# Attention block on eight cores: shorter runs of value products, later sums, a later GpSimd addition, a longer warm-up

## What was changed

TensorE's 16, 2 and 6 rounds of warm-up become 21, 3 and 9. VectorE adds the last tile of section 5 where TensorE did it (TENSOR_TILES[5] from 1 to 0). The second image's sums jobs of sections 5 and 6 move from local steps 18 and 26 to 19 and 27, where they stand behind the value products of two tiles. In the pairs of steps 48, 49 and 56, 57, which have no jobs, one tile's value products follow the scores of each step, instead of two tiles' after the odd one. GpSimd's addition of a section waits until VectorE has made all additions of the section before, and no longer only the first of them.

```diff
-WARM_UPS = {None: 16, ("mean",): 2}
+WARM_UPS, WARM_ROUNDS = {None: 21, ("mean",): 3}, 9
...
-GPS_TILES, TENSOR_TILES = 2, (0, 1, 0, 0, 0, 1, 0, 2)
+GPS_TILES, TENSOR_TILES = 2, (0, 1, 0, 0, 0, 0, 0, 2)
...
-    (14, ("out", 1, 0, 1)), (18, ("sums", 2)), (20, ("out", 0, 1, 1)), (22, ("out", 1, 1, 1)), (26, ("sums", 3)),
+    (14, ("out", 1, 0, 1)), (19, ("sums", 2)), (20, ("out", 0, 1, 1)), (22, ("out", 1, 1, 1)), (27, ("sums", 3)),
...
+LIGHT = (48, 56)
...
                             if S > 0 and h == 0:
-                                pool.wait_ge(added_v, ADDED[S - 1] + 1)
+                                pool.wait_ge(added_v, ADDED[S])
...
-                        nc.tensor.matmul(banks[j][:, :], rows[:, P * i:P * i + P], rows[:, 0:HALF], start=True, stop=True)
+                        nc.tensor.matmul(banks[j][:, :], rows[:, P * (i % MB):P * (i % MB) + P], rows[:, 0:HALF], start=True, stop=True)
...
-                    warm_up_rows(6)
+                    warm_up_rows(WARM_ROUNDS)
...
-                    if T >= LAST_STEP - 1:
+                    if T >= LAST_STEP - 1 or T // 2 * 2 in LIGHT:
                         values(T - 2)
                     elif T % 2 == 1 and T >= 3:
                         values(T - 3)
```

## What the kernel has to compute

```python
xn = _group_norm(x, gn_scale, gn_bias).reshape(B, Cc, N)      # 16 x 256 x 1024
q = jnp.einsum('oc,bcn->bon', wq, xn) + bq[None, :, None]
k = jnp.einsum('oc,bcn->bon', wk, xn) + bk[None, :, None]
v = jnp.einsum('oc,bcn->bon', wv, xn) + bv[None, :, None]
# 8 heads of 32 rows each
attn = jnp.einsum('bhcn,bhcm->bhnm', q, k) * (1.0 / jnp.sqrt(jnp.float32(d)))
attn = jax.nn.softmax(attn, axis=-1)
out = jnp.einsum('bhnm,bhcm->bhcn', attn, v).reshape(B, Cc, N)
out = jnp.einsum('oc,bcn->bon', wo, out) + bo[None, :, None]
return x + out.reshape(B, Cc, H, W)
```

## Where the time went without the edit

| | |
|---|---|
| median of 3 runs | 228.01 us (227.44 to 238.38) |
| profiled execution, its own time | 228.66 us |
| its span (core 7; the cores: 224.0 to 226.9) | 226.9 us |
| TensorE, VectorE, ScalarE, GpSimd busy | 93%, 84%, 72%, 28% |
| chain that ended last | TensorE 66%, VectorE 18%, issue 7% |
| mean granted clock, cores 2 and 7 | 0.992, 0.976 |

### One profiled run, no edit

How to read it: one execution, slowest core, us unless ns; L and a number is a source line. 1 busy time by engine, 2 the same in 40 slices (tenths; PEclk the granted TensorE clock), 3 DMA queues, 4 the chain that set the end, 5 groups by cost and what they waited for, 6 DMA issues and landing times.

```text
span 226.9 us, 3309 instructions; the slowest of 8 cores (224.0 to 226.9 us)
## 1 busy us (share of the span) xinstructions
PE 211.6 (93%) x1214; PEld 112.1 (49%) x1214; DVE 189.5 (84%) x220; ACT 163.4 (72%) x175; POOL 63.1 (28%) x31
## 2 busy tenths in 40 slices
PE   7799899999889999999999599999998999899991
PEld 7757785453355535553655135553653355344440
DVE  3485889999999969998999979987995599679661
ACT  2266389899948878998788739997777777777501
POOL 8517654100900082007100830026004400450000
PEclk9959999999999999999999969999999999999999
DMA  6934543232200030333000212341003000300112
GB/s 133 312 123 185 189 185 141 109 134 82 98 0 0 3 142 0 139 139 142 3 0 3 92 46 80 117 159 66 3 0 95 0 0 3 94 0 0 61 34 92
DMA packets 10260, 18.17 MB, mean 80 GB/s; under 512 B 1152, under 2 KB 2304, under 8 KB 10240
## 3 DMA queue, kind: packets, MB, share of 16 engines
q1 hardware_dynamic: 10096, 17.64, 22.6%
q10 hardware_dynamic: 144, 0.26, 0.4%
HBM read 3.22 MB, written 2.10 MB: 23 GB/s over the span
## 4 chain that ended last, share of the span: by engine, by line
PE 66%; DVE 18%; issue 7%; ACT 3%; DMA 3%; SPq 1%; POOL 0%; DVEq 0%; ACTq 0%; POOLq 0%
PE st L893 22%; PE po L908 20%; DVE acc_v L697 9%; PE pj L773 6%; PE pj L834 6%; DMA xs<-x 3%; PE pj L804 3%; PE st L834 2%; ACT probs L483 2%; DVE scaled L558 2%; PE pj L958 1%; PE po L804 1%; DVE gn L530 1%; DVE by_head L575 1%; PE pj L860 1%
## 5 line engine op out<-in xcount | busy, mean ns | idle before, releaser
L483 ACT ACTIVATE probs<-st,neg_bound 128x1024 f32<-128x1024 f32 x128 | 136.9, 1114 | 36.9 <-PE st L893 33.6
L697 DVE TENSOR_TENSOR acc_v<-acc_v,probs 128x2048 f32<-128x2048 f32 x36 | 84.3, 2342 | 1.0
L893 PE MATMUL st<-qs,ks 128*128 128x512 f32 x256 | 80.2, 426 | 3.7 <-ACT probs L483 2.9
L393 POOL TENSOR_TENSOR acc_g<-probs 128x1024 f32<-128x1024 f32 x16 | 44.1, 2780 | 123.7 <-ACT probs L483 106.9
L893 PEld LDWEIGHTS st<-qs,ks 128*128 128x128 f32 x256 | 42.8, 190 | 51.1 <-ACT probs L483 29.0
L908 PE MATMUL po<-probs,v 128*32 128x512 f32 x512 | 62.0, 600 | 0.0
L908 PEld LDWEIGHTS po<-probs,v 128*32 128x32 f32 x512 | 13.4, 109 | 31.3 <-issue 29.6
L697 DVE TENSOR_TENSOR acc_v<-acc_g,probs 128x2048 f32<-128x2048 f32 x8 | 18.3, 2284 | 0.0
L617 DVE STREAM_TRANSPOSE scratch<-pj 128x512 f32<-128x512 f32 x7 | 5.0, 711 | 10.2 <-PE pj L804 10.2
L669 DVE TENSOR_REDUCE norms<-pj 128x1 f32<-128x512 f32 x12 | 8.2, 685 | 3.3 <-PE pj L860 3.3
L412 ACT ACTIVATE part_h<-pj,vec 128x512 fp32r<-128x512 f32 x13 | 9.0, 690 | 2.0 <-PE pj L834 1.9
(11 more groups left out here) (141 smaller groups left out, 216.2 us busy)
## 6 DMA issues: line engine op xcount, KB each, us to landing
qs<-part_h SPq DMA_DIRECT2D x16, 256.0 KB, 2.5
ks<-part_h SPq DMA_DIRECT2D x12, 256.0 KB, 2.6
qs<-part_l SPq DMA_DIRECT2D x8, 256.0 KB, 2.4
ks<-part_l SPq DMA_DIRECT2D x6, 256.0 KB, 2.4
out<-xs SPq DMA_DIRECT2D x3, 512.0 KB, 4.3
xs<-x SPq DMA_DIRECT2D x4, 256.0 KB, 4.4
xs<-x SPq DMA_DIRECT2D x1, 1024.0 KB, 8.9
ks<-oh SPq DMA_DIRECT2D x4, 256.0 KB, 3.2
```

Source lines behind the costliest of these rows:

```text
L393: nc.gpsimd.tensor_tensor(acc_g[:, hs, :], probs[:, (T - 1) % RING, hs, :], probs[:, T % RING, hs, :], ALU.add).then_inc(added_g, 1)
L483: nc.scalar.activation(probs[:, T % RING, 2 * h:2 * h + 2, :], st[h][:, :, :], ACT.Exp, bias=neg_bound[:, g:g + 1], scale=SCALE).then_inc( ...
L697: nc.vector.tensor_tensor(acc_v[:, :, :], before[:, :, :], probs[:, T % RING, :, :], ALU.add).then_inc(added_v, 1)
L893: ins = nc.tensor.matmul(st[e][:, j, :], ks[0:K, g, 2 * e + j, P * m:P * m + P], qs[0:K, g, 2 * e + j, HALF * h:HALF * h + HALF], start=Tr ...
```

## Timing with the edit

The edit cost 2.7% of the run time.

The changed kernel took 233.93 us (median of 4 runs, 233.76 to 234.21), 1.0274 times the kernel before (95% interval 1.0246 to 1.0301). Some executions on this chip are disturbed and take 10 to 18 us more, which is why the 4 runs of before reach from 227.44 to 246.26 us; the ratios leave those out. The forecast range ended at 229.6 us.

The account below looks back on a forecast made before the run. TensorE was taken to set the pace nearly everywhere, with VectorE's late acc_v setting the end. The terms -3.3 - 0.6 + 3.0 = -0.9 us gave 227.1 us, range 224.3 to 229.6 us.

Parts of the forecast that it names:

- -3.3 us behind section 3: At 130 us: with GpSimd held, VectorE's last addition ends about 2.1 us earlier and the clock's fall largely goes; 3.3 us gained.
- -0.6 us in the prologue: From 12 to 16 us: longer warm-up keeps the clock, worth 1.4 us, less 0.8 us for the later first mean product.
- +3.0 us at the end: Last section: TensorE wants acc_v at 214.6 us, but it is complete at 217.5 us, so the end comes 3.0 us later.
- the chain from VectorE's additions over GpSimd to VectorE: Section 6's additions end near 199.3 us, GpSimd at 204.0, then VectorE's 13.5 us complete acc_v at 217.5 instead of 213.06.
- The way to a slower kernel that the forecast named: Clock not back in the prologue or at 130 us, late GpSimd start held in full: 229.7 us; over 2% slower 0.1.
- The shorter runs and the tile less on TensorE: Between steps 48 and 60: saves some 0.6 us, hidden under the 3.0 us later end.

## Looking back

### Why the forecast was wrong

The forecast was 227.1 us, no change to speak of (-3.3 us behind section 3, -0.6 us in the prologue, +3.0 us at the end); 233.93 us was measured, 2.7% more than before.

**The main cause.** The sums job of section 6 was moved from an even to an odd step. VectorE's program makes the addition of the step before and only then inverts the sums and normalizes. At the even step there is no such addition; at the odd one it is the first of the next section, and it needs GpSimd's two. TensorE has output products of that normalized section in step 60, ahead of the scores of step 61, and stood 8.08 us for them, 206.34 + 0.69 us being the end of VectorE's work. With the normalization alone put ahead of that addition the kernel took 228.13 us, 5.8 us less; with the sums jobs back at the even steps and the rest of the change kept it took 224.64 us, 9.3 us less, so that 3.5 us come from the sums being a step later in any order. With that one job moved in the kernel before it took 237.59 instead of 228.76 us. (The changed kernel was measured apart from these, beside a kernel before that was about 1 us faster; by the ratios the 5.8 and 9.3 us are about 7 and 10 us.)

**The step that failed.** The forecast saw the addition ahead of the normalization and the chain from VectorE's additions over GpSimd to VectorE, and had it end in one place only: the complete acc_v, which TensorE wants for the last sums, 3.0 us late. TensorE did not wait there. The last acc_v was complete at 215.46 us (210.79 + 4.67) and TensorE took it at 220.02, as it was late itself. The chain was even later than forecast. An estimate: without the wait at step 60 TensorE would have wanted acc_v at 209.75 us (197.91 plus the 11.84 us from step 60 to these sums in the kernel before), 5.7 us before it was complete; 0.88 us of this VectorE itself stood for the late output products. The forecast left out the other reader of the same chain, the output products of step 60 that need the normalization. They stand in TensorE's order well ahead of the last sums, and everything behind them waits. A wait of 8.1 us with a slower stretch behind it, 9.5 us in all, took the place of the 3.0 us. The way to a slower kernel that the forecast named, a clock that doesn't come back in the prologue or at 130 us, is not the one that came.

**GpSimd's later start: right, in mechanism and size, where it acts alone.** The forecast gave 3.3 us for the shorter addition behind section 3 and the clock behind it. GpSimd's wait alone took the kernel from 228.76 to 225.57 us, 3.2 us; VectorE's two additions took 4.68 instead of 6.76 us, TensorE did not wait (2.44 us before), and its sums took 1.06 instead of 1.46 us. The Trainium skill, page "SBUF — State Buffer", section "Who interferes with whom", says that a VectorE instruction with two SBUF inputs contends with a GpSimd instruction that reads SBUF, that the port pair which the two share is an exclusive lock, and that the order of issue decides who blocks. The trace agrees: GpSimd's two additions take 4.7 us apart from VectorE's and 6.75 us in their midst, and VectorE's two 6.76 instead of 4.68 us. In the changed kernel the later start has a price too, for it lengthens the wait at step 60 from 6.00 to 8.08 us. With GpSimd's old wait and the rest of the change the kernel took 1.0262 times the kernel before, against 1.0274 as it was made (235.27 and 233.93 us, each beside its own measurement of the kernel before): there the later start neither gains nor loses anything that the runs can show.

**The prologue: right in the clock in this run, mis-sized in the cost.** The forecast had 1.4 us for the clock kept and took off 0.8 us, as it put the first mean product behind the longer warm-up. On the slowest core it was not behind it: in the changed kernel the warm-up ends at 9.21 us and the mean product starts at 9.76, as its data come (on cores 2, 3 and 4 it did follow the warm-up without a wait). The granted clock from 12 to 16 us was 1.00 on all eight cores of the changed kernel's profiled run, against 0.50 on three cores before and 0.78 and 0.84 on two more. Luck had a part: with the same warm-up and the sums back at the even steps two cores, the slowest among them, were at 0.57 and 0.62. What the warm-up alone is worth stays open; its four runs took 227.48, 227.67, 238.70 and 238.75 us against 228.95 us.

**The shorter runs and the tile less on TensorE.** The forecast gave 0.6 us between steps 48 and 60, hidden under the late end. From the start of step 48 to that of step 60 the changed kernel took 32.82 instead of 33.30 us, so 0.5 us were gained. Split by the trace for the last of them: the pair of steps 56 and 57 takes 4.60 instead of 5.45 us, and the pair 58 and 59 takes 6.33 instead of 5.46 us, since nothing fills TensorE's even step once the sums have left it. So in these two pairs the 0.85 us of the shorter run are given back by the moved sums. With the sums at even steps GpSimd's wait, the warm-up, the shorter runs and the tile less come to 224.64 us together, 0.9 us under GpSimd's wait alone, though the intervals of the two ratios overlap (0.9799 to 0.986 and 0.9845 to 0.9913); how that splits among the other three was not tried.

### What to carry to other kernels

Moving a job by one step can swap it with its neighbour in the program of another engine: write down the order of each engine's program before and after, and follow the delayed result to every reader, the one that stands first in the pacing engine's order above all. A job that fills the gap in which an engine waits for another costs little there; moved away it leaves the gap behind and takes its time elsewhere (0.87 us here). When the additions of one engine draw out those of another (6.76 instead of 4.68 us here), a later start can be a gain, but only as long as nothing urgent stands in line behind that work.

### What the runs showed of the hardware

A short wait can be enough for TensorE's clock to fall, and the same wait need not be. In the run with the normalization put first all eight cores stood 2.75 us at step 60. On three of them, the slowest core 0 among them, the output products behind it ran at once at the lower of the two levels, 1.2 instead of 2.4 GHz (1.05 us for a pair that takes 0.63 us otherwise). The other five stayed at the higher level, as core 2 shows:

```profile
201.71 0.70 PE L781 MATMUL pj<-xh,woh 128*128 128x512 f32 x2 [2.75 <-DVE xl L638]
202.25 0.63 PE L781 MATMUL pj<-xl,woh 128*128 128x512 f32 x2
```

Behind the wait of 2.44 us in the kernel before, the granted clock of 128 to 134 us was 0.72 to 0.76 on all eight cores; with the longer warm-up alone one core kept 1.00 behind it. Behind the waits of 1.51 to 1.57 us with the sums at even steps every core stayed at 1.00, and behind those of 5.4, 6.0 and 8.1 us at step 60 every core ran at the lower level. A wait can therefore be dearer than its length: 8.08 us of waiting cost 9.5 us in step 60 of the changed kernel.

VectorE's tiny product by_head (128x8 numbers) took 0.17 us between GpSimd's two additions in section 3 of the changed kernel and 2.19 us in section 5, where it met them. The length of such an instruction tells of its neighbour, not of its size:

```profile
106.18 0.17 DVE L578 TENSOR_TENSOR by_head<-head_sb,norm 128x8 f32<-128x8 f32 x1
...
150.95 2.19 DVE L578 TENSOR_TENSOR by_head<-head_sb,norm 128x8 f32<-128x8 f32 x1
```
